# Expert layer with sorted slots: gates and ranks of four tiles sooner, gate products of 16 columns, the list product ahead of the last dense one, six gather buffers

## The chip, the cores and the metric

One core of a Trainium2 chip runs the whole program. The metric is device time in microseconds (us).

## The reference, cut to what matters

A decoder block over 16 x 64 = 1024 tokens of width 512: self-attention, cross-attention, and a layer of eight experts, each followed by a residual sum and a layer norm. The change is about the third part:

```python
def ffn(x, W_gate, b_gate, W_e, b_e):          # 8 experts, each 512 x 512
    logits = x @ W_gate + b_gate
    _, top_idx = top_k(logits, 2)
    y_all = relu(einsum('bsd,edh->bseh', x, W_e) + b_e)
    return take_along_axis(y_all, top_idx[..., None], axis=2).mean(axis=2)
x = layernorm(x + ffn(x, ...))
```

## The kernel before

The 1024 tokens are eight tiles of 128. Every matrix product of float32 values is made of three: each operand is split into a high part (a copy rounded by ScalarE) and a low part (what is left, by DVE or GpSimd), and `products` (L63) adds low by high, high by low and high by high (lines 66, 67, 68).

`cross_attention` (L1086) runs 16 steps, written out at both ends and looped between. Its SP streams weights through five of the eight places of `raw`; near the end it loads the experts 4, 2 and 3 (`CROSS_E`) and stores the rows of tiles 1 to 3 to a scratch tensor `xd` in DRAM. In its last step DVE takes statistics and norms of tiles 0 to 3 (`nt2.invert`, L73 to L83), TensorE turns them, and they are split.

`experts` (L1619) is a block of its own; an engine goes through its list in program order, and semaphores join the lists.

- Tiles 4 to 7 are normalized, turned (`turn_late`, L1789) and split. `gates(t)` multiplies tile t by the gate weights: 4 chunks x 3 products of 8 columns into the bank `GT`. The gate weights `wg` are loaded and split at the start of this block.
- `choose` (L1952 to L1962) compares all logits of all eight tiles pairwise, ranks them, and marks the two best experts of each token; `count` (L1967) sums the marks over tiles, and two products with `mat` (L1847, L1848), waiting for `counted`, sum over rows. `number` (L1976 to L1986) gives each token of tiles 1 to 7 a slot in a list sorted by expert, 21 slot tiles of 128 rows; `mark` (L1991 to L2000) fills `found` and `places`; `owners` names each slot tile's expert.
- The list product (L1854, 14 float32 products of 42 columns, two records each) makes of `places` and `found` the row numbers, and `lists` (L2014 to L2017) turns them into the indices `x_at` and `y_at`.
- Tile 0 doesn't go through the list: it is multiplied by all eight experts (`dense`), five of them ahead of the slots (`FRONT`) and three behind them (`BACK`). Each dense item is 12 products of 512 columns on TensorE, a bias addition on DVE (`bias_of`, L1938), a relu on ScalarE (L1878), and an addition to tile 0's rows on GpSimd (`add`, L2082).
- Five experts (`LOADED`) come as 20 units of 256 KB through five places of `raw` (`RING`): SP loads unit m (L1738) once the low part of unit m - 5 is made; ScalarE makes the high part (L1874), GpSimd three low parts of four (L2076), DVE the fourth (`weights_lo`, L1933: units 3, 7, 11, 15, 19).
- Slot s: GpSimd gathers 128 rows of `xd` (L2086, an indirect DMA) into one of three buffers, which are the places 0 to 2 of `raw`, so that the first gather waits for the low parts of the last units; TensorE turns them (`turn_slots`, L1816), ScalarE and DVE split them (L1883, L1945), TensorE multiplies (`slots`, 12 products with the weights of the slot's expert), then bias, relu, and an indirect scatter to `yd` (L2091). Before `scatter(s)` GpSimd issues `gather(s + 3)`, which waits until slot s has been turned.
- At the end SP reads `yd` back (L1770) once all slots are scattered; GpSimd and DVE add the two rows of each token (L2114, L2058), and the layer norm follows.

The order of TensorE in the middle:

```python
dense(0, FRONT[0])
pe.wait_ge(wg_lo, 1)
gates(1); turn_late(4); turn_late(5); gates(2)
turn_late(6); turn_late(7); gates(3); gates(0)
for t in LATE: gates(t)
dense(1, FRONT[1]); dense(2, FRONT[2])
# two sums (numbered), dense(3), dense(4), list product (listed)
```

and of DVE: split of the late tiles, `weights_lo(0)`, `bias_of(0)`, `choose`, `count`, `bias_of(1)`, `number`, `mark`, `weights_lo(1)`, `owners`, `bias_of(2)`, `weights_lo(2)`, `lists`, `bias_of(3)`, `weights_lo(3)`, `weights_lo(4)`, `slots_lo(0)`, `bias_of(4)`, and then slot by slot.

Of the kernel before, what the change touches and what calls it, by code (L numbers as in the profile page):

```python
# [11 lines left out]
F32 = mybir.dt.float32  # L12
F32R = mybir.dt.float32r
I32 = mybir.dt.int32
ALU = mybir.AluOpType
# [22 lines left out]
CROSS_E, FRONT, BACK = (4, 2, 3), (4, 2, 3, 5, 6), (0, 1, 7)  # L38
# [1047 lines left out]
def cross_attention(nc, top, nt, nt2, w_q, w_kv, w_d, causal_bias, w_e):  # L1086
# [6 lines left out]
    with ExitStack() as ctx:  # L1093
# [73 lines left out]
        def _(sp):  # L1167
# [9 lines left out]

            stream(0)
# [160 lines left out]
        def _(act):  # L1339
# [111 lines left out]
            experts_hi(0)  # L1451
            step(2 * G - 1, G - 1, 1, more=False)

        @block.vector
        def _(dve):
# [57 lines left out]
            def step(s, hf, first=False, more=True):  # L1513
# [105 lines left out]
def experts(nc, top, nt, nt_out, w_gate, b_gate, w_e, b_e, before, table, sums, out):  # L1619
# [5 lines left out]
    with ExitStack() as ctx:  # L1625
# [18 lines left out]
        wg_raw = sb("wg_raw", [P, C, E])  # L1644
        wg = split("wg", [P, C, E])
        bg = sb("bg", [P, E])
        be = sb("be", [P, E * D])
        pred = sb("pred", [P, E, E])
        tab = sb("tab", [P, sum(TABLE.values())])
        mat = sb("sums", [P, 2, P])  # L1650
# [46 lines left out]
        g_in, be_in, tab_in = sem("g_in"), [sem("be_in0"), sem("be_in1")], sem("tab_in")  # L1697
        wg_hi, wg_lo = sem("wg_hi"), sem("wg_lo")
        gated, chosen, counted, numbered = sem("gated"), sem("chosen"), sem("counted"), sem("numbered")
        hot, listed, rows_listed, experts_listed = sem("hot"), sem("listed"), sem("rows_listed"), sem("experts_listed")  # L1700
        gathered = [sem(f"gathered{i}") for i in range(3)]
# [31 lines left out]
        def _(sp):  # L1733
# [48 lines left out]
        def _(pe):  # L1782
# [29 lines left out]
            def turn_slots(s):  # L1812
                pe.wait_ge(gathered[s % 3], 16 * (s // 3) + 16)
                wait(pe, s_lo, s - 1)
                for c in range(C):
                    last = nc.tensor.transpose(T[s % 2][:, c * P:(c + 1) * P], gathered_x[s % 3][:, c * P:(c + 1) * P],  # L1816
# [27 lines left out]
            dense(2, FRONT[2])  # L1844
# [5 lines left out]
            dense(3, FRONT[3])  # L1850
            dense(4, FRONT[4])
# [4 lines left out]
            last.then_inc(listed, 1)  # L1856
# [363 lines left out]
```

## Time and profile before

| | |
|---|---|
| median of 3 runs | 961.5 us (959.0 to 962.22) |
| the profiled execution's own time | 961.46 us |
| its span | 959.7 us |
| its mean granted clock | 0.945 |
| PE busy | 878.4 us, 92% of the span |
| DVE, ACT, POOL busy | 509.5, 415.8, 408.6 us |
| moved | 66.75 MB |

The span runs from the first to the last instruction; the time is that of the whole execution. PE is TensorE, DVE VectorE, ACT ScalarE, POOL GpSimd and SP the engine that issues plain DMAs. The granted clock is a share of TensorE's full 2.4 GHz: 1.00 is full, 0.50 is 1.2 GHz. Records of products overlap, since they are pipelined, so the distance of two starts says what one costs. The experts' block begins at about 780 us.

### The profile page before, as it was taken

The page shows a single profiled execution, that of the slowest core. Times are in us where ns is not written, and L with a number is a line of the kernel's source. Part 1 is how long each engine was busy: PE and PEld are TensorE (multiplying, and loading weights), DVE is VectorE, ACT ScalarE, POOL GpSimd, SP SyncE. Part 2 cuts the span into 40 slices and gives each one's busy share as a digit, 9 for nine tenths or more (in the row PEclk, how much of TensorE's full clock was granted, in tenths as well). Part 3 has the DMA queues.
Part 4 walks back from the last instruction along what each step waited for, and adds up shares of the span by engine and source line. Part 5 has one row for each costly group of instructions (what it writes and reads, how often), then busy time and mean ns, then how long its engine had stood idle before and what let it go on. Part 6 is the DMA issues. An engine that isn't in the chain of part 4 may idle for free. (4 is left out here: it accounts for less than half of the span.)

```text
span 959.7 us, 14117 instructions
## 1 busy us (share of the span) xinstructions
PE 878.4 (92%) x4944; PEld 717.6 (75%) x4944; DVE 509.5 (53%) x882; ACT 415.8 (43%) x775; POOL 408.6 (43%) x403
## 2 busy tenths in 40 slices
PE   7699999998999999999999999999999689589970
PEld 5588887886788888888888888888887579467750
DVE  6988889785433534434443443453443754524327
ACT  5666667844533442443433434345244422233321
POOL 4777778860513313403403402412422614365543
PEclk9799999999999999999999999999999785779995
DMA  9231110311301101101201201201301144334453
GB/s 314 59 122 33 34 34 23 89 24 57 88 23 45 45 23 44 44 22 44 59 6 44 66 0 44 66 0 44 98 0 45 58 135 160 88 111 143 148 182 120
DMA packets 32477, 66.75 MB, mean 70 GB/s; under 512 B 4656, under 2 KB 4912, under 8 KB 32176
## 3 DMA queue, kind: packets, MB, share of 16 engines
q1 hardware_dynamic: 29072, 55.14, 18.6%
q0 software_dynamic: 3360, 11.01, 3.5%
q8 instruction: 27, 0.44, 0.2%
q14 instruction: 18, 0.15, 0.0%
HBM read 52.51 MB, written 9.44 MB: 65 GB/s over the span
## 5 line engine op out<-in xcount | busy, mean ns | idle before, releaser
L66 PE MATMUL cR<-room_hi,room_lo 128*128 128x512 f32 x496 | 195.1, 393 | 1.5 <-DVE k_lo L1458 1.5
L68 PE MATMUL cR<-room_hi 128*128 128x512 f32 x496 | 193.6, 390 | 0.0
L67 PE MATMUL cR<-room_lo,room_hi 128*128 128x512 f32 x496 | 193.5, 390 | 0.0
L1576 POOL TENSOR_TENSOR room_lo<-raw,room_hi 128x512 fp32r<-128x512 f32 x60 | 75.7, 1296 | 119.2 <-ACT room_hi L1354 119.2
L1581 POOL TENSOR_TENSOR c_probs<-c_probs,c_mx 128x1024 f32<-128x1024 f32 x16 | 30.5, 1909 | 194.7 <-DVE c_mx L1497 194.7
L1458 DVE TENSOR_TENSOR room_lo<-cR,room_hi 128x512 fp32r<-128x512 f32 x60 | 41.5, 691 | 128.2 <-ACT room_hi L1360 128.2
L66 PEld LDWEIGHTS cR<-room_hi,room_lo 128*128 128x128 f32 x496 | 93.4, 188 | 21.0 <-issue 1.9
L68 PEld LDWEIGHTS cR<-room_hi 128*128 128x128 f32 x496 | 93.4, 188 | 19.5
L67 PEld LDWEIGHTS cR<-room_lo,room_hi 128*128 128x128 f32 x496 | 93.5, 188 | 18.8
L1360 ACT ACTIVATE room_hi<-cR 128x512 fp32r<-128x512 f32 x60 | 35.9, 598 | 131.3 <-PE cR L68 131.3
L1511 DVE TENSOR_TENSOR x_tok<-cR,x_tok 128x512 f32<-128x512 f32 x64 | 44.1, 689 | 43.6 <-PE cR L68 43.3
L1458 DVE TENSOR_TENSOR room_lo<-cO,room_hi 128x512 fp32r<-128x512 f32 x64 | 41.2, 686 | 44.6 <-ACT room_hi L1401 44.6
L1384 ACT ACTIVATE scores_t<-cS 64x256 f32<-64x256 f32 x128 | 48.4, 378 | 6.9 <-PE cS L68 5.1
L1584 POOL TENSOR_TENSOR c_probs<-c_probs,c_den 128x1024 f32<-128x1024 f32 x16 | 30.5, 1905 | 47.8 <-DVE c_den L1505 47.8
L66 PE MATMUL cR<-room_hi,wkv_lo 128*128 128x512 f32 x120 | 49.8, 415 | 0.5 <-DVE room_lo L1458 0.5
L68 PE MATMUL cR<-room_hi,wkv_hi 128*128 128x512 f32 x120 | 47.0, 392 | 0.0
L67 PE MATMUL cR<-room_lo,wkv_hi 128*128 128x512 f32 x120 | 47.0, 392 | 0.0
L1389 ACT ACTIVATE c_probs<-c_probs 128x1024 f32<-128x1024 f32 x16 | 17.0, 1061 | 68.1 <-POOL c_probs L1581 68.1
L2076 POOL TENSOR_TENSOR room_lo<-raw,room_hi 128x512 fp32r<-128x512 f32 x15 | 20.5, 1397 | 54.7 <-ACT room_hi L1874 54.7
L1401 ACT ACTIVATE room_hi<-cO 128x512 fp32r<-128x512 f32 x64 | 34.8, 595 | 17.5 <-PE cO L1278 17.5
L1354 ACT ACTIVATE room_hi<-raw 128x512 fp32r<-128x512 f32 x60 | 32.8, 621 | 17.6 <-PE cR L68 17.6
L66 PE MATMUL eF<-room_hi,wkv_lo 128*128 x84 | 35.8, 426 | 2.5 <-issue 1.0
(290 smaller groups left out, 2123.5 us busy)
## 6 DMA issues: line engine op xcount, KB each, us to landing
raw<-in_w_q SPq DMA_DIRECT2D x32, 256.0 KB, 2.9
raw<-in_w_d SPq DMA_DIRECT2D x32, 256.0 KB, 2.9
raw<-in_w_e SPq DMA_DIRECT2D x20, 256.0 KB, 4.9
room_hi<-room_hi SPq DMA_DIRECT2D x32, 128.0 KB, 2.3
raw<-in_w_kv SPq DMA_DIRECT2D x16, 256.0 KB, 2.9
raw<-in_w_qkv SPq DMA_DIRECT2D x12, 256.0 KB, 5.2
raw<-in_w_e SPq DMA_DIRECT2D x3, 1024.0 KB, 5.2
x_tok<-in_x_rows SPq DMA_DIRECT2D x1, 2048.0 KB, 11.5
```

What stands on the lines that cost most here:

```text
L66: nc.tensor.matmul(out, ll, rh, start=start, stop=False)
L67: nc.tensor.matmul(out, lh, rl, start=False, stop=False)
L68: return nc.tensor.matmul(out, lh, rh, start=False, stop=stop)
L1354: nc.scalar.activation(dst, src, ACT.Copy).then_inc(w_hi, 1)
L1360: nc.scalar.activation(q[0][:, :, h, :], R[h % 2][:, :].rearrange("p (t s) -> p t s", s=S), ACT.Copy).then_inc(q_hi, 1)
L1384: last = nc.scalar.activation(st[rows, t, :], SC[t % 2][rows, b * 256:(b + 1) * 256], ACT.Copy)
L1401: nc.scalar.activation(out_cols(ot[0], u, b), O[b][:, :].rearrange("p (t h s) -> p t h s", t=2, h=HG), ACT.Copy).then_inc(o_hi, 1)
L1458: return nc.vector.tensor_tensor(dst, src, hi.bitcast(F32), ALU.subtract).then_inc(done, 1)
L1511: nc.vector.tensor_tensor(row, R[t % 2][:, :], row, ALU.add).then_inc(y_added, 1)
L1576: nc.gpsimd.tensor_tensor(dst, raw[:, n, :], hi.bitcast(F32), ALU.subtract).then_inc(w_lo, 1)
L1581: nc.gpsimd.tensor_tensor(v2, v2, mx[:].unsqueeze(2).broadcast_to([P, 4 * TH, S]), ALU.subtract).then_inc(shifted, 1)
L1584: nc.gpsimd.tensor_tensor(v2, v2, den[:].unsqueeze(2).broadcast_to([P, 4 * TH, S]), ALU.mult).then_inc(probs_done, 1)
```

## The change

- The small tables, the gate weights, and their split move into `cross_attention`: five DMAs ahead of its weight stream, ScalarE's copy after `experts_hi(0)`, DVE's subtraction in the last step ahead of `nt2.invert`.
- High and low gate weights lie side by side, `[P, C, 2E]`. A tile's gates are 4 x 2 products: high rows by 16 columns, low rows by the 8 high columns; DVE adds the two halves.
- TensorE starts with the gates of tiles 0 to 3, then turns tiles 4 to 7, then the first dense item, then their gates. `choose` and `count` work on four tiles at a time.
- The dense item of expert 6 moves behind the slots; the list product stands ahead of the last dense item in front. In SP's list the first bias row moves behind the first five units, the two others behind unit 15.
- Six gather buffers: three in `places`, three in `raw`. The first three gathers no longer wait for the last two units.
- ScalarE makes units 8 to 15 once four tiles are gated; before, units 8 to 11 waited for all eight and units 12 to 19 for the ranks.

```diff
-CROSS_E, FRONT, BACK = (4, 2, 3), (4, 2, 3, 5, 6), (0, 1, 7)
+CROSS_E, FRONT, BACK = (4, 2, 3), (4, 2, 3, 5), (6, 0, 1, 7)
...
+            sp.dma_start(top["wg_raw"][:], w_gate).then_inc(top["tab_in"], 16)
+            sp.dma_start(top["bg"][:], b_gate.to_broadcast([P, E])).then_inc(top["tab_in"], 16)
+            sp.dma_start(top["pred"][:], before).then_inc(top["tab_in"], 16)
+            sp.dma_start(top["tab"][:], table).then_inc(top["tab_in"], 16)
+            sp.dma_start(top["mat"][:].rearrange("p n q -> p (n q)"), sums).then_inc(top["tab_in"], 16)
             stream(0)
...
             experts_hi(0)
+            act.wait_ge(top["tab_in"], 80)
+            nc.scalar.activation(top["wg"][:, :, 0:E], top["wg_raw"][:], ACT.Copy).then_inc(top["wg_hi"], 1)
             step(2 * G - 1, G - 1, 1, more=False)
...
                 if not more:
+                    dve.wait_ge(top["wg_hi"], 1)
+                    nc.vector.tensor_tensor(top["wg"][:, :, E:], top["wg_raw"][:], top["wg"][:, :, 0:E].bitcast(F32),
+                                            ALU.subtract).then_inc(top["wg_lo"], 1)
                     nt2.invert(dve, EARLY)
...
-        gathered_x = [raw[:, i, :] for i in range(3)]
+        gathered_x = [flat_places[:, i * D:(i + 1) * D] for i in range(3)] + [raw[:, i, :] for i in range(3)]
+        RX = len(gathered_x)
...
-            sp.dma_start(wg_raw[:], w_gate).then_inc(g_in, 16)
-            bias_row(2, 5, be_in[0])
             for m in range(RING):
                 load(m)
-            sp.dma_start(bg[:], b_gate.to_broadcast([P, E])).then_inc(tab_in, 16)
-            sp.dma_start(pred[:], before).then_inc(tab_in, 16)
-            sp.dma_start(tab[:], table).then_inc(tab_in, 16)
-            sp.dma_start(mat[:].rearrange("p n q -> p (n q)"), sums).then_inc(tab_in, 16)
+            bias_row(2, 5, be_in[0])
...
+            for m in range(2 * C, 4 * C):
+                load(m)
             bias_row(5, E, be_in[1])
-            for m in range(2 * C, 3 * C):
-                load(m)
             bias_row(0, 2, be_in[1])
-            for m in range(3 * C, UNITS):
+            for m in range(4 * C, UNITS):
                 load(m)
...
             def gates(t):
                 pe.wait_ge(nt.lo, t + 1)
+                hi, lo = nt.cols(0, t), nt.cols(1, t)
                 for c in range(C):
-                    last = products(nc, GT[:, t * E:(t + 1) * E], [nt.cols(part, t)[:, c, :] for part in range(2)],
-                                    [a[:, c, :] for a in wg], start=(c == 0), stop=(c == C - 1))
+                    nc.tensor.matmul(GT[:, t * 2 * E:(t + 1) * 2 * E], hi[:, c, :], wg[:, c, :], start=(c == 0), stop=False)
+                    last = nc.tensor.matmul(GT[:, t * 2 * E:t * 2 * E + E], lo[:, c, :], wg[:, c, 0:E], start=False,
+                                            stop=(c == C - 1))
                 last.then_inc(gated, 1)
...
+            pe.wait_ge(top["wg_lo"], 1)
+            for t in range(TH):
+                gates(t)
+            for t in LATE:
+                turn_late(t)
             dense(0, FRONT[0])
-            pe.wait_ge(wg_lo, 1)
-            gates(1)
-            turn_late(4)
-            turn_late(5)
-            gates(2)
-            turn_late(6)
-            turn_late(7)
-            gates(3)
-            gates(0)
             for t in LATE:
                 gates(t)
             dense(1, FRONT[1])
-            dense(2, FRONT[2])
...
-            dense(3, FRONT[3])
-            dense(4, FRONT[4])
+            dense(2, FRONT[2])
             pe.wait_ge(hot, 1)
...
             last.then_inc(listed, 1)
+            dense(3, FRONT[3])
...
-            act.wait_ge(g_in, 16)
-            nc.scalar.activation(wg[0][:], wg_raw[:], ACT.Copy).then_inc(wg_hi, 1)
-            weights_hi(range(0, 2))
+            weights_hi(range(0, 1))
             act.wait_ge(nt.shifted, 1)
...
-            weights_hi(range(2, 2 * C))
-
-            act.wait_ge(gated, NT)
-            weights_hi(range(2 * C, 3 * C))
+            weights_hi(range(1, 2 * C))
+
+            act.wait_ge(gated, TH)
+            weights_hi(range(2 * C, 4 * C))
             act.wait_ge(chosen, 1)
             for i in range(2):
                 relu(i, outs[i], share[:, FRONT[i]:FRONT[i] + 1])
-            weights_hi(range(3 * C, UNITS))
+            act.wait_ge(gated, NT)
+            weights_hi(range(4 * C, UNITS))
...
-            dve.wait_ge(wg_hi, 1)
-            v.tensor_tensor(wg[1][:], wg_raw[:], wg[0][:].bitcast(F32), ALU.subtract).then_inc(wg_lo, 1)
+            choose(range(TH))
             nt.split_lo(dve, LATE, LATE_BANKS)
+            count(range(1, TH))
             weights_lo(0)
+            choose(LATE)
+            count(LATE)
             dve.wait_ge(be_in[0], 16)
             bias_of(0, FRONT[0])
-            choose()
-            count()
-            bias_of(1, FRONT[1])
             number()
             mark()
+            bias_of(1, FRONT[1])
             weights_lo(1)
             owners()
-            bias_of(2, FRONT[2])
             weights_lo(2)
             lists()
+            bias_of(2, FRONT[2])
...
             def gather(s):
-                wait(pool, turned, s - 2)
+                wait(pool, turned, s - RX + 1)
...
+            for s in range(3):
+                gather(s)
             wait_lo(pool, UNITS - 2)
             wait_lo(pool, UNITS - 1)
-            gather(0)
-            gather(1)
-            gather(2)
+            for s in range(3, RX):
+                gather(s)
             for i in range(NF):
                 add(i, outs[i % 2], i)
             pool.wait_ge(rows_listed, 2)
             for s in range(NS):
-                if s + 3 < NS:
-                    gather(s + 3)
+                if s + RX < NS:
+                    gather(s + RX)
                 scatter(s)
```

`choose(ts)` does the comparisons of before on the tiles `ts`, after two additions (low half and bias, then high half) instead of one; `count(ts)` sums the marks of those tiles.

## Rows read from the trace of the kernel before

**Rows 1.** The chain of waits; columns: start us, us, what

```profile
824.72 4.34 DMA raw<-in_w_e
...
839.09 1.15 POOL raw L2086
...
840.55 3.57 DMA raw<-x_rows_scratch,x_at
```

**Rows 2.** Windows, the slot stage; PE, PEld, DVE, ACT, POOL busy, PEclk, DMA share, GB/s

```profile
850.60:925.00 74.40, 70.11 (x333) 55.17 (x332) 28.21 (x41) 22.48 (x40) 37.47 (x39) 1.00 0.41 135
```

**Rows 3.** Timeline, PE's transposes of gathered rows (L1816) in the slot stage

```profile
850.68 0.60 PE L1816 MATMUL eT<-ident,raw 128*128 128x128 f32 x4
...
872.32 0.60 PE L1816 MATMUL eT<-ident,raw 128*128 128x128 f32 x4
...
875.53 0.60 PE L1816 MATMUL eT<-ident,raw 128*128 128x128 f32 x4
...
915.52 0.60 PE L1816 MATMUL eT<-ident,raw 128*128 128x128 f32 x4
```

**Rows 4.** Timeline, POOL: last additions of the dense items and first of the rows back

```profile
928.77 1.28 POOL L2082 TENSOR_TENSOR x_tok<-raw,x_tok 128x512 f32<-128x512 f32 x1 [1.44 <-ACT raw L1878]
...
931.48 1.26 POOL L2082 TENSOR_TENSOR x_tok<-raw,x_tok 128x512 f32<-128x512 f32 x1 [1.43 <-ACT raw L1878]
...
933.06 9.93 POOL L2114 TENSOR_TENSOR x_tok<-room_hi,x_tok 128x512 f32<-128x512 f32 x7 [0.31 <-DMA room_lo<-y_rows_scratch]
```

**Rows 5.** Timeline, SP and ScalarE at the start of cross-attention

```profile
223.42 0.43 SPq L1176 DMA_DIRECT2D raw<-in_w_q  x1
...
239.23 2.18 ACT L1354 ACTIVATE room_hi<-raw 128x512 fp32r<-128x512 f32 x4
```

**Rows 6.** Timeline, DVE in cross-attention's last step

```profile
758.74 1.27 DVE L73 TENSOR_SCALAR ln_mv<-ln_mv 128x4 f32<-128x4 f32 x1
...
762.49 0.16 DVE L82 SCALAR_TENSOR_TENSOR ln_tmp<-ln_tmp,ln_mv 128x4 f32<-128x4 f32 x1
```

**Rows 7.** Timeline, PE: start of the experts' stage, gate products, dense products

```profile
780.65 0.47 PE L66 MATMUL eF<-room_hi,k_lo 128*128 128x512 f32 x1 [1.12 <-PEq L1093]
...
785.29 0.25 PE L68 MATMUL eG<-wg_hi,room_hi 128*128 128x8 f32 x1
...
785.40 0.25 PE L66 MATMUL eG<-wg_hi,room_lo 128*128 128x8 f32 x1
...
807.92 0.35 PE L68 MATMUL eG<-wg_hi,room_hi 128*128 128x8 f32 x1
...
808.14 0.77 PE L66 MATMUL eF<-room_hi,k_lo 128*128 128x512 f32 x1
...
812.98 0.46 PE L68 MATMUL eF<-room_hi,k_hi 128*128 128x512 f32 x1
```

**Rows 8.** Timeline, DVE and POOL from the ranks to the numbering

```profile
808.58 0.69 DVE L1956 TENSOR_TENSOR places<-logits 128x512 f32<-128x512 f32 x1
...
809.02 4.76 POOL L2076 TENSOR_TENSOR room_lo<-raw,room_hi 128x512 fp32r<-128x512 f32 x3 [9.26 <-ACT room_hi L1874]
...
809.18 1.77 DVE L1957 TENSOR_TENSOR places<-logits 128x512 f32<-128x512 f32 x1
...
815.39 1.38 DVE L1967 TENSOR_TENSOR ahead<-ahead,mine 128x8 f32<-128x8 f32 x7
...
824.01 0.68 DVE L1933 TENSOR_TENSOR room_lo<-raw,room_hi 128x512 fp32r<-128x512 f32 x1
```

**Rows 9.** DMA issues by line: KB each, median us to landing

```profile
be<-in_b_e SPq DMA_DIRECT2D x2, 768.0 KB, 6.1
...
be<-in_b_e SPq DMA_DIRECT2D x1, 512.0 KB, 7.4
```

**Rows 10.** Timeline, PE: a dense product after a pause, and the list product

```profile
824.84 0.76 PE L66 MATMUL eF<-room_hi,k_lo 128*128 128x512 f32 x1 [4.55 <-DVE room_lo L1933]
...
830.09 3.25 PE L1854 MATMUL eG<-found,places 128*128 128x42 f32 x28
```

More of the change, by code:

```diff
@@ L1083, in split_lo, with cross_attention @@
                                          ALU.subtract).then_inc(self.lo, 1)
-def cross_attention(nc, top, nt, nt2, w_q, w_kv, w_d, causal_bias, w_e):
+def cross_attention(nc, top, nt, nt2, w_q, w_kv, w_d, causal_bias, w_e, w_gate, b_gate, before, table, sums):
     with ExitStack() as ctx:
@@ L1616, with experts @@
 TABLE = {"tiles": TS, "starts": NS + 1, "nth": NS, "places": P, "rows": 2 * TS, "dest": 2 * TS, "spare": NS}
-def experts(nc, top, nt, nt_out, w_gate, b_gate, w_e, b_e, before, table, sums, out):
+def experts(nc, top, nt, nt_out, w_e, b_e, out):
     with ExitStack() as ctx:
@@ L1640, in experts @@
         xs = [a[:] for a in top["wkv"]]
-        gathered_x = [raw[:, i, :] for i in range(3)]
         pre = [top["v_cols"][:], raw[:, 5, :]]
         outs = [raw[:, i, :] for i in (6, 7, 3, 4)]
-        wg_raw = sb("wg_raw", [P, C, E])
-        wg = split("wg", [P, C, E])
-        bg = sb("bg", [P, E])
+        wg, bg, pred, tab, mat = [top[name] for name in ("wg", "bg", "pred", "tab", "mat")]
         be = sb("be", [P, E * D])
-        pred = sb("pred", [P, E, E])
-        tab = sb("tab", [P, sum(TABLE.values())])
-        mat = sb("sums", [P, 2, P])
         logits, rank = sb("logits", [P, NT, E]), sb("rank", [P, NT, E])
@@ L1696, in experts @@
         we_hi, we_lo, we_lo_dve = sem("e_we_hi"), sem("e_we_lo"), sem("e_we_lo_dve")
[L1697 to L1698 removed]
+        be_in = [sem("be_in0"), sem("be_in1")]
         gated, chosen, counted, numbered = sem("gated"), sem("chosen"), sem("counted"), sem("numbered")
         hot, listed, rows_listed, experts_listed = sem("hot"), sem("listed"), sem("rows_listed"), sem("experts_listed")
[L1701 removed]
+        gathered = [sem(f"gathered{i}") for i in range(RX)]
         turned, s_hi, s_lo = sem("s_turned"), sem("s_hi"), sem("s_lo")
@@ L1812, in turn_slots @@
             def turn_slots(s):
-                pe.wait_ge(gathered[s % 3], 16 * (s // 3) + 16)
+                pe.wait_ge(gathered[s % RX], 16 * (s // RX) + 16)
                 wait(pe, s_lo, s - 1)
                 for c in range(C):
-                    last = nc.tensor.transpose(T[s % 2][:, c * P:(c + 1) * P], gathered_x[s % 3][:, c * P:(c + 1) * P],
+                    last = nc.tensor.transpose(T[s % 2][:, c * P:(c + 1) * P], gathered_x[s % RX][:, c * P:(c + 1) * P],
                                                ident[:])
@@ L1964, in count, with choose @@
-            def count():
-                for t in range(TS):
-                    last = v.tensor_tensor(ahead[:, t + 1, :], ahead[:, t, :], mine[:, t, :], ALU.add)
-                    if t < TS - 1:
+            def choose(ts):
+                a, b, n = ts[0], ts[-1] + 1, len(ts)
+                parts = GT[:, 0:2 * NT * E].rearrange("p (t k e) -> p t k e", t=NT, k=2)
+                rows, wins, even = logits[:, a:b, :], beats[:, a:b], ties[:, a:b]
+                dve.wait_ge(gated, b)
+                chain.link(v.tensor_tensor(rows, parts[:, a:b, 1, :], bg[:].unsqueeze(1).broadcast_to([P, n, E]), ALU.add))
+                chain.link(v.tensor_tensor(rows, parts[:, a:b, 0, :], rows, ALU.add))
+                own = rows.unsqueeze(3).broadcast_to([P, n, E, E])
+                other = rows.unsqueeze(2).broadcast_to([P, n, E, E])
+                v.tensor_tensor(wins, other, own, ALU.is_gt)
+                chain.link(v.tensor_tensor(even, other, own, ALU.is_equal))
+                chain.link(v.tensor_tensor(even, even, pred[:].unsqueeze(1).broadcast_to([P, n, E, E]), ALU.mult))
+                chain.link(v.tensor_tensor(wins, wins, even, ALU.add))
+                chain.link(v.tensor_reduce(rank[:, a:b, :], wins, AX.X, ALU.add))
+                if a == 0:
+                    v.tensor_scalar(share[:], rank[:, 0, :], 1.5, 0.5, ALU.is_lt, ALU.mult).then_inc(chosen, 1)
+                    a = 1
+                chain.link(v.tensor_scalar(mine[:, a - 1:b - 1, :], rank[:, a:b, :], 1.5, None, ALU.is_lt))
@@ L1969, in count @@
+            def count(ts):
+                for t in ts:
+                    last = v.tensor_tensor(ahead[:, t, :], ahead[:, t - 1, :], mine[:, t - 1, :], ALU.add)
+                    if t < NT - 1:
                         chain.link(last)
-                last.then_inc(counted, 1)
+                    else:
+                        last.then_inc(counted, 1)
             def number():
@@ L2044, in _ @@
             slots_lo(0)
[L2045 removed]
+            bias_of(3, FRONT[3])
             dve.wait_ge(experts_listed, 1)
@@ L2153, in program @@
                        io["alibi"], io["head_rows"], io["ctx_cols"], io["w_q"], io["w_kv"])
-        cross_attention(nc, top, ln1, ln2, io["w_q"], io["w_kv"], io["w_d"], io["causal"], io["w_e"])
-        experts(nc, top, ln2, ln3, io["w_gate"], io["b_gate"], io["w_e"], io["b_e"], io["before"], io["tables"],
-                io["sums"], out)
+        top.update({
+            "wg_raw": ctx.enter_context(nc.sbuf_tensor("wg_raw", [P, C, E], F32)),
+            "wg": ctx.enter_context(nc.sbuf_tensor("wg", [P, C, 2 * E], F32R)),
+            "bg": ctx.enter_context(nc.sbuf_tensor("bg", [P, E], F32)),
+            "pred": ctx.enter_context(nc.sbuf_tensor("pred", [P, E, E], F32)),
+            "tab": ctx.enter_context(nc.sbuf_tensor("tab", [P, sum(TABLE.values())], F32)),
+            "mat": ctx.enter_context(nc.sbuf_tensor("sums", [P, 2, P], F32)),
+        })
+        cross_attention(nc, top, ln1, ln2, io["w_q"], io["w_kv"], io["w_d"], io["causal"], io["w_e"], io["w_gate"],
+                        io["b_gate"], io["before"], io["tables"], io["sums"])
+        experts(nc, top, ln2, ln3, io["w_e"], io["b_e"], out)
 def tables(np):
```

22 lines of the change are left out of this document (3 added, 19 removed).

## The prediction, made before the changed kernel ran

> **What bounds the kernel now.** I read the chain of waits first, then the windows, then the timelines of PE, DVE and POOL. The change leaves the long cross-attention stage almost alone; all that it moves lies after 780 us. In the chain, look at what stands between the counting of tokens and the first gathered row: a weight load that SP starts at 824.72, the first gather on POOL at 839.09, its landing after 840.55 [rows 1]. So the slot stage begins when the last eight weight quarters have gone through load, ScalarE's copy and the low halves, 14.4 us after SP was let go; TensorE has nothing to do at the end of that. From 850.6 to 925 PE is busy 70.1 of 74.4 us at a full granted clock [rows 2], and yet each slot takes more than its work: the transposes of slots 2 and 20 start at 850.68 and 915.52, 64.84 us for 18 slots, 3.60 each, where two that wait for nothing stand 3.21 apart [rows 3]. Every third one waits for its gather. Last comes the tail: POOL's additions of the dense items end at 932.74, and its first addition of rows that came back starts at 933.06, after only 0.31 us of waiting for its transfer [rows 4]. POOL and the transfer are done together there, and what makes either later makes the end later.
>
> All sums are against the profiled execution: span 959.7, time 961.46, which is 0.04 below the median of the runs, so nothing is corrected.
>
> **Part by part.** Loads moved to the start of cross-attention: five small issues stand ahead of its weight stream. SP issued its fifth early weight at 223.42, and ScalarE reads the first at 239.23 [rows 5]. Five issues at 0.43, or twice that for strided ones, are 2 to 4 us against some 12 of cover: nothing. Without that cover it would be those 2 to 4.
>
> Gate weights split in cross-attention: ScalarE's part is smaller than a 0.55 us copy and lies in a wait of that engine. DVE's part stands in front of the row statistics on which TensorE waits. There a tiny operation takes 1.27 us at 758.74 while POOL makes low halves, and 0.16 at 762.49 once POOL is done [rows 6]. One more slow one takes the place of the third slow one, so about +0.2; bounds 0.16 and 1.27.
>
> Gates: 64 products instead of 96, since high and low gate weights share one of 16 columns. Each costs its weight load: starts stand 0.11 apart while the clock is full (785.29, 785.40) and 0.22 at half (807.92 to the next at 808.14) [rows 7]. That 16 columns cost what 8 do I take from the list product, whose 42 columns take 3.25/28 = 0.12 at a full clock [rows 10]. The first four tiles start where PE starts, 780.65, with weights ready: 32 x 0.11 = 3.5 to 32 x 0.22 = 7.0; at 785.40 the clock was still full, and soon after it was not, so part of them will run at either: I take the middle, 5.3: 785.9. Sixteen transposes, bounded by the same weight load, 3.5: 789.4. The first dense product at half clock: the twelve from 808.14 stand 0.43 apart until the clock is back at 812.98 [rows 7], 5.1: 794.5. Gates of the other four, 3.5 to 7.0, taken 5.0: 799.5, where before they end at 808.14. The late tiles' low halves, four splits behind DVE's first ranks, should be there by some 792, in time.
>
> Ranks: DVE ranks the first four tiles while TensorE turns the late ones. Left behind the last gates is half of it. A 128x512 comparison takes 0.69 alone and 1.77 while POOL runs its three low halves (809.02, 4.76) [rows 8]. At half width I estimate 0.42 for each of four comparisons and the reduction, with two small additions and a threshold 2.9; four counts at 0.2 (1.38 for seven), 0.8: 3.7 in all. But ScalarE no longer holds units 8 to 11 back until all gates are done, so POOL has three of them for just this stretch: up to three operations wait 0.8 each, +2.4. I take the upper value, as the same neighbours collided before: counted at 805.7 instead of 816.77. The Trainium skill (SBUF — State Buffer, on the shared port pair) says that a DVE operation with two SBUF inputs and a GpSimd one that reads SBUF exclude each other for a whole instruction, while a reduction never contends. By that rule the order of arrival decides, and without a collision the sum would be 2.4 us lower; the 1.77 agrees.
>
> Numbering and marking: 7.24 us from the end of the counts to DVE's low half at 824.01 [rows 8]. No weight can keep POOL busy there, because unit 12's buffer needs unit 7's low half, which DVE makes only after marking. Two bias additions now lie around it: the first hides beside PE's sums, the second (0.7) does not. So 805.7 + 7.24 + 0.7 + 0.7 for the low half = 814.3: SP is released 10.4 us sooner than at 824.72. The list product moves ahead of the last dense one, off this path: it starts at about 812.6 after a pause of some 4 us, and after a pause of 4.55 the clock was half [rows 10]; 28 x 0.22 = 6.2, done at 819, some 9 us before POOL asks for the list. The dense product behind it, another 5.1, ends before 825.
>
> Stream to the gather: before, 14.4. Two bias rows (768 and 512 KB) now lie between unit 15 and unit 16. They landed 6.1 and 7.4 us after issue [rows 9]. They are issued about 3 us after unit 12 and so land by 10.4; the last unit is issued only when unit 14 has its low half, 8 to 9 after unit 12. Most of it overlaps: I take +1.0, with 0 and, were they one after another with half of it hidden, +4.4 as bounds. The first three gathers no longer wait for unit 19's low half (up to -1.5), since they go to the place table. First gather at 839.09 - 10.4 + 1.0 = 829.7, 9.4 sooner.
>
> Six gathers at once: POOL issues three more (1.3 each) before it adds the dense items, and ScalarE's copy of slot 1 stands behind two relus that wait for those additions. The transposes of slot 2, and slot 1's products right behind them, began at 850.68 [rows 3], 11.6 after the first gather at 839.09; I get 12.1: +0.5 (0 to 2). With three buffers each third slot paid; with six none should: 18 x (3.60 - 3.21) = -7.0. POOL's load per slot, a gather and a scatter at 1.3 each, is 2.6 of 3.2, so it does not take over.
>
> Tail: a fourth dense item after the slots. The additions stand 2.71 apart [rows 4], so POOL's end moves 2.7 later against the slots, while the transfer still arrives 0.3 after the old end: +2.4.
>
> Sum: +0.2 - 9.4 + 0.5 - 7.0 + 2.4 = -13.3, so 961.46 - 13.3 = 948.2.
>
> **Rivals.** (A) Six buffers gain nothing, because something else, such as the scatters' buffers, holds a slot at 3.60: -6.3, 955.2. For it: the return of four scatter buffers is unchanged. Against it: slots that do not wait for a gather run at 3.21. 0.10. (B) The front gains nothing: the bias rows sit in the load stream for their whole 13.5 us, with what follows behind them. Then the first gather is at 829.7 + 12.5 = 842.2: +0.2 + 3.1 + 0.5 - 7.0 + 2.4, 960.7, no change; it is also the case in which "sooner" is not sooner. Against it: loads and bias rows overlapped before. 0.05. (C) Slower: the clock. TensorE rests before slot 0 and now again for a microsecond before slot 1. Should the clock stay at half through the first slots, each costs 12 x (0.43 - 0.23) + 4 x 0.11 = 2.8 more. Five such slots eat the gain; eight give +22.4, 970.6. Against it: it came back 4.8 us after the dense product at 808.14 began [rows 7], and pauses of a microsecond at every third slot never took it away [rows 2]. 0.03. The forecast's own case: 0.80. The last 0.02 is for neither.
>
> **The numbers.** The likeliest case gives 948.2. Its own bounds: both gate groups at a full clock (-3.3), no collision (-2.4), a quicker stream (-1.5 to -2.5) make 940 to 941; both at half (+3.7), the stream at +4.4 instead of +1.0 and slot 1 at +2 make 956.8. Not all fall together, so I give 943.5 to 956, which takes in A. Within 0.3% (2.9 us, about what a measurement can tell) counts as the same. Faster: the forecast and A with part of the rest, 0.91. Same: 0.05. Slower: 0.04.
>
> **What would show it.** First gate product at 780.7 and the last near 799.5; counts done at 803 to 807; SP's unit 12 at 812 to 816; first gather near 830 (later by 4 or more: the bias rows); transposes of slots 3.2 apart with no wait for a transfer; four items after the slots, and POOL's first addition of returned rows waiting for POOL itself, not for the transfer. A comparison of 128x256 near 0.4 or near 1.3 decides the collision. Wrong would be: transposes still 3.6 apart (A), a granted clock below full after the second slot (C), or a gap ahead of the first gather as long as before.

## The result and the profile after

The changed kernel takes 945.75 us in the median of 4 runs (944.2 to 947.2), the kernel before 961.86 beside it: ratio 0.984, 95% interval 0.981 to 0.986, so 16.1 us faster (forecast 13.3). The profiled execution has a span of 944.0 (time 945.8), against 959.7: 15.7 less. Where those went, from one landmark to the next, in the two profiles:

| stretch | before | after | change | forecast |
|---|---|---|---|---|
| to the start of the experts' block (SP's first issue in it) | 780.60 | 780.76 | +0.2 | +0.2 |
| from there to the first gather | 58.49 | 47.25 | -11.2 | -9.4 |
| first gather to the transposes of slot 2 | 11.59 | 10.44 | -1.2 | +0.5 |
| slot 2 to slot 20 | 64.84 | 59.14 | -5.7 | -7.0 |
| slot 20 to the first addition of returned rows | 17.54 | 19.82 | +2.3 | +2.4 |
| the rest | 26.64 | 26.59 | 0.0 | 0 |

Busy time of the engines hardly says it. First part of the page after:

```profile
PE 863.5 (91%) x4912; PEld 705.9 (75%) x4912; DVE 515.5 (55%) x891; ACT 416.1 (44%) x775; POOL 407.0 (43%) x403
```

PE is busy 14.9 us less than the 878.4 of before: 32 gate products fewer, and more of the rest at a full clock. That the span fell by about as much doesn't say why; PE still has its pauses in front. The slot stage, in the windows (columns as in [rows 2]):

```profile
838.40:910.00 71.60, 70.37 (x346) 57.91 (x345) 29.66 (x43) 24.25 (x44) 38.96 (x39) 1.00 0.41 135
```

In [rows 2] PE was busy for 94% of such a stretch, here for 98%: it now sets the pace of the slots itself. PE's timeline shows where it did not, and the clock in the front:

```profile
782.53 0.36 PE L1798 MATMUL eG<-wg,room_hi 128*128 128x16 f32 x1
782.74 0.35 PE L1799 MATMUL eG<-wg,room_lo 128*128 128x8 f32 x1
...
786.37 1.97 PE L1790 MATMUL eT<-ident,x_tok 128*128 128x128 f32 x8
...
789.51 0.48 PE L66 MATMUL eF<-room_hi,k_lo 128*128 128x512 f32 x1
...
792.33 0.17 PE L1798 MATMUL eG<-wg,room_hi 128*128 128x16 f32 x1
...
810.47 6.20 PE L1851 MATMUL eG<-found,places 128*128 128x42 f32 x28 [6.28 <-DVE places L2002]
...
838.45 0.60 PE L1819 MATMUL eT<-ident,places 128*128 128x128 f32 x4
840.27 0.50 PE L66 MATMUL eF<-room_hi,wkv_lo 128*128 x1 [1.23 <-DVE wkv_lo L1942]
...
843.14 0.60 PE L1819 MATMUL eT<-ident,raw 128*128 128x128 f32 x4
...
897.59 0.60 PE L1819 MATMUL eT<-ident,places 128*128 128x128 f32 x4
```

The gate products begin 0.11 apart and stand 0.21 apart from 782.53 on (782.53, 782.74): the clock halved there. The twelve products of the first dense item take 2.8 us (789.51 to 792.33), 0.23 each, so it was back. It fell once more behind the late gates: the second dense item, off the path to the ranks, starts its products 0.43 apart from 796.55 to 799.53. From the third slot's transposes to the next stand 4.69 us, with a wait of 1.23 for slot 1's low half; from 843.14 to 897.59 are 17 slots at 3.20.

DVE's timeline, from the cross-attention's last step to the low half that lets SP go:

```profile
758.77 1.25 DVE L1543 TENSOR_TENSOR wg<-wg_raw,wg 128x32 fp32r<-128x32 f32 x1
759.95 1.28 DVE L73 TENSOR_SCALAR ln_mv<-ln_mv 128x4 f32<-128x4 f32 x1
...
762.48 0.16 DVE L81 TENSOR_TENSOR ln_tmp<-ln_rstd 128x4 f32<-128x4 f32 x1
...
794.80 1.72 DVE L1930 TENSOR_TENSOR room_lo<-raw,room_hi 128x512 fp32r<-128x512 f32 x1
...
796.88 1.06 DVE L1955 TENSOR_TENSOR places<-logits 128x256 f32<-128x256 f32 x1
797.86 0.41 DVE L1956 TENSOR_TENSOR places<-logits 128x256 f32<-128x256 f32 x1
...
799.89 0.77 DVE L1968 TENSOR_TENSOR ahead<-ahead,mine 128x8 f32<-128x8 f32 x4
...
801.41 0.22 DVE L1978 TENSOR_TENSOR over<-eS,tab 128x56 f32<-128x56 f32 x1
...
802.67 1.00 DVE L1985 SCALAR_TENSOR_TENSOR slot<-slot,mine 128x56 f32<-128x56 f32 x1
803.71 0.21 DVE L1986 TENSOR_REDUCE at<-slot 128x7 f32<-128x56 f32 x1
...
804.07 0.79 DVE L1988 TENSOR_TENSOR at<-both,at 128x7 f32<-128x7 f32 x1
804.89 1.50 DVE L1993 TENSOR_TENSOR places<-at,tab 128x308 f32<-128x308 f32 x1
...
810.33 0.68 DVE L1935 TENSOR_TENSOR raw<-eF,be 128x512 f32<-128x512 f32 x1
810.93 0.68 DVE L1930 TENSOR_TENSOR room_lo<-raw,room_hi 128x512 fp32r<-128x512 f32 x1
```

And POOL's:

```profile
802.30 3.75 POOL L2077 TENSOR_TENSOR room_lo<-raw,room_hi 128x512 fp32r<-128x512 f32 x3 [4.65 <-ACT room_hi L1872]
...
828.01 1.15 POOL L2087 DMA_INDIRECT places<-x_rows_scratch,x_at  x1 [0.17 <-issue]
...
835.44 5.56 POOL L2083 TENSOR_TENSOR x_tok<-raw,x_tok 128x512 f32<-128x512 f32 x4
...
917.41 9.93 POOL L2116 TENSOR_TENSOR x_tok<-room_hi,x_tok 128x512 f32<-128x512 f32 x7
```

Read the two side by side. Of the late ranks one comparison of 256 columns takes 1.06, the next 0.41, the four counts 0.77: they went nearly undisturbed. Just before them it was otherwise: POOL makes low halves from 790.99 to 797.65, and beside them the three counts of the first tiles take 2.91 (from 791.85; 1.38 for seven in [rows 8]) and DVE's low half of unit 3 takes 1.72 (0.68 at 810.93). So DVE turned to the late gates at 796.44, 0.48 after the last of them ended (795.96), where it is 0.04 behind the gates of the first four tiles (786.51 to 786.55). But POOL makes three low halves from 802.30, and within them DVE needs 1.00, 0.79 and 1.50 for three operations that take 0.22, 0.17 and 0.48 undisturbed. From the start of the numbering (801.41) to the end of marking (810.33) are 8.92 us; before it was 6.50 (817.51 to 824.01). The low half at 810.93 is the one that SP waits for. At the end POOL runs from its last addition of a dense item (916.20, 1.26) straight into the returned rows, with no wait.

The stream to the first gather, in SP's timeline and in the chain of waits:

```profile
796.55 16.85 SPq L1744 DMA_DIRECT2D raw<-in_w_e  x8
813.44 0.91 SPq L1747 DMA_DIRECT2D be<-in_b_e  x2
814.39 4.72 SPq L1744 DMA_DIRECT2D raw<-in_w_e  x4
```

```profile
814.39 8.50 DMA raw<-in_w_e
822.97 0.64 ACT room_hi L1872
823.68 1.18 POOL room_lo L2077
```

Unit 12 is issued at 811.64 (824.72 before, [rows 1]); the chain goes through unit 16, issued right behind the bias rows, 8.50 us to landing, then ScalarE, then POOL, then the gather: 16.4 us in all, where it was 14.4.

### The profile page after: what moved, and what is told of

The parts are those of the page before. It is cut to its first block and busy times, and to the rows that moved or that the text cites. A ratio compares the mean times of both kernels' runs of the same rounds, so it can differ in the third digit from the quotient of the medians.

```text
span 944.0 us, 14066 instructions
## 1 busy us (share of the span) xinstructions
PE 863.5 (91%) x4912; PEld 705.9 (75%) x4912; DVE 515.5 (55%) x891; ACT 416.1 (44%) x775; POOL 407.0 (43%) x403
## 5 line engine op out<-in xcount | busy, mean ns | idle before, releaser
L1518 DVE TENSOR_TENSOR x_tok<-cR,x_tok 128x512 f32<-128x512 f32 x64 | 44.1, 689 | 43.9 <-PE cR L68 43.6
L921 POOL TENSOR_TENSOR probs<-probs,mx 128x1024 f32<-128x1024 f32 x16 | 31.3, 1958 | 14.0 <-DVE mx L679 14.0
```

What stands on the lines that cost most here:

```text
L921: nc.gpsimd.tensor_tensor(v, v, mx[:, half(f)].unsqueeze(2).broadcast_to([P, NH // 2, S]), ALU.subtract).then_inc(shifted, 1)
L1518: nc.vector.tensor_tensor(row, R[t % 2][:, :], row, ALU.add).then_inc(y_added, 1)
```

## The experiments

Each run started from the changed kernel unless said otherwise, and ran beside the kernel before on the same chip (960.5, 958.9 and 959.4 for runs 1 to 4, 5 to 8 and 9 to 12). The block began anywhere from 777.8 to 785.1 in these profiles, though no run changes anything ahead of it but what the change itself moved there; so lengths are taken from its start. Each length is from one profiled execution, while the median is of all runs. "Numbering" runs from its first operation to the end of marking.

| run | median | ratio (95%) | block to first gather | numbering | slots 2 to 20 | block to end |
|---|---|---|---|---|---|---|
| before | 961.86 | 1 | 58.5 | 6.5 | 64.8 | 179.1 |
| changed | 945.75 | 0.984 (0.981-0.986) | 47.3 | 8.9 | 59.1 | 163.2 |
| 1 six buffers alone | 954.87 | 0.994 (0.991-0.997) | 55.3 | 6.5 | 61.3 | 171.8 |
| 2 three buffers | 951.91 | 0.992 (0.989-0.994) | 46.2 | 8.1 | 64.7 | 168.8 |
| 3 bias rows sooner | 941.55 | 0.979 (0.973-0.985) | 43.6 | 8.5 | 59.3 | 159.5 |
| 4 low halves sooner | 940.23 | 0.979 (0.973-0.984) | 39.9 | 11.4 | 62.2 | 157.7 |
| 5 five dense in front | 945.72 | 0.985 (0.981-0.989) | 46.8 | 8.7 | 61.6 | 163.5 |
| 6 96 gate products | 953.86 | 0.993 (0.990-0.996) | 50.9 | 6.5 | 58.7 | 166.9 |
| 7 ranks at once | 948.96 | 0.991 (0.988-0.994) | 49.3 | 6.5 | 58.0 | 165.4 |
| 8 runs 3, 4, 5 together | 936.80 | 0.976 (0.972-0.980) | 37.1 | 8.5 | 60.0 | 151.9 |
| 9 changed, again | 945.06 | 0.985 (0.981-0.989) | 46.0 | 7.8 | 58.0 | 162.0 |
| 10 POOL held back | 947.05 | 0.987 (0.983-0.991) | 47.1 | 6.5 | 59.2 | 163.1 |
| 11 early additions | 941.54 | 0.981 (0.978-0.985) | 43.1 | 15.1 | 58.4 | 157.5 |
| 12 the same, four in front | 939.66 | 0.978 (0.974-0.982) | 44.0 | 14.7 | 57.7 | 157.9 |

**1. Six buffers alone**, in the kernel before.

```diff
-gathered_x = [raw[:, i, :] for i in range(3)]
+gathered_x = [flat_places[:, i * D:(i + 1) * D] for i in range(3)] + [raw[:, i, :] for i in range(3)]
+RX = len(gathered_x)
...
-                if s + 3 < NS:
-                    gather(s + 3)
+                if s + RX < NS:
+                    gather(s + RX)
```

> The kernel before with six gather buffers and nothing else of the change; all gathers still wait for the last two low halves. Theory (distance of the buffers paid for every third slot): transposes of the slots 3.21 apart instead of 3.60, -7.0 us; slot 1 begins up to 1 later, since POOL issues six gathers before it adds five dense items; first gather still at 839.1. Total 955 to 956. Rival (something else holds a slot, such as the four scatter buffers): 3.60 stays, 961 to 963.

Its slots 2 to 20 took 61.3. Transposes of slots 2 and 3 in its timeline of PE:

```profile
844.36 0.60 PE L1817 MATMUL eT<-ident,places 128*128 128x128 f32 x4
...
851.23 0.60 PE L1817 MATMUL eT<-ident,raw 128*128 128x128 f32 x4
```

One gap of 6.87, and then 17 of 3.20 each (slot 20 is turned at 905.67): the buffers end the wait in every third slot, but POOL now issues six gathers before its five additions, and ScalarE copies slot 1 only behind a relu that waits for them. PE waits 1.83 for slot 1's low half at 846.79 and then makes eight products at half the clock, and 3.7 of the 7 us go there. The front differs by 3 us in this run with nothing changed in it: PE's clock fell later, 9.5 us after the block's start (at about 787.3) instead of 5.3 (at 785.9), and its last gate product ended 24.9 us after the block's start instead of 27.5.

**2. Three buffers** in the changed kernel.

```diff
-gathered_x = [flat_places[:, i * D:(i + 1) * D] for i in range(3)] + [raw[:, i, :] for i in range(3)]
+gathered_x = [flat_places[:, i * D:(i + 1) * D] for i in range(3)]
```

> The changed kernel with three gather buffers, all in the place table; everything else as changed. Theory: 3.60 per slot comes back, +7.0, less 0.3 for a sooner slot 1: 952 to 953, first gather still at 828. Rival (the earlier front, not the buffers, had made the slots faster): 946.

Two of its later transposes, on PE:

```profile
898.93 0.66 PE L1819 MATMUL eT<-ident,places 128*128 128x128 f32 x4 [0.47 <-DMA places<-x_rows_scratch,x_at]
...
902.94 0.60 PE L1819 MATMUL eT<-ident,places 128*128 128x128 f32 x4
```

The wait for the gather is back, 64.7 us for 18 slots as before, and the block is 5.5 longer. The six buffers are worth 5.6 us of slots in the new order, and 3.5 in the old one (run 1); the distance of 3.60 was the gathers' doing, not the scatters'.

**3. The bias rows** ahead of unit 12, not of unit 16.

```diff
-            for m in range(2 * C, 4 * C):
+            for m in range(2 * C, 3 * C):
                 load(m)
             bias_row(5, E, be_in[1])
             bias_row(0, 2, be_in[1])
-            for m in range(4 * C, UNITS):
+            for m in range(3 * C, UNITS):
```

> The changed kernel with the last two bias rows issued between unit 11 and unit 12, in the time in which SP waits for unit 7's low half. Theory (1.25 MB of bias rows ahead of unit 16 lengthen the stream from 14.4 to 16.4): first gather 16.4 -> 14.4 after unit 12's issue, at 826.0, total 943.7. Rival (the stream is set by five buffers and POOL's halves, the rows flow beside it): first gather stays within 0.5 of 828.0, total 945.7.

Its chain of waits:

```profile
813.91 4.17 DMA raw<-in_w_e
...
821.19 1.08 POOL room_lo L2077
...
825.60 1.15 POOL places L2087
```

The weight unit on the chain, here unit 14, lands 4.17 us after issue instead of 8.50, and unit 12 to first gather takes 12.5 us instead of 16.4. Two broadcast rows of 768 and 512 KB in front of a weight unit cost 3.9, far more than I had charged.

**4. DVE's low halves of units 7 and 11 sooner**, which are what SP waits for.

```diff
             count(LATE)
+            weights_lo(1)
             dve.wait_ge(be_in[0], 16)
             bias_of(0, FRONT[0])
             number()
+            weights_lo(2)
             mark()
             bias_of(1, FRONT[1])
-            weights_lo(1)
             owners()
-            weights_lo(2)
```

> The changed kernel with DVE's low half of unit 7 right behind the counts and that of unit 11 ahead of the marking. Theory (marking holds SP back, and so the stream, the first gather and all behind it): unit 12 issued near 801.5 instead of 811.6, POOL's low halves collide with numbering and marking and cost 1 to 5, the list becomes the bound, first gather near 819 to 821, total 936 to 939. Rival (collisions eat it: each of some nine DVE operations waits 0.8 to 1.2): list ready 8 later, first gather 825 to 828, total 943 to 946.

The first gather comes 7.3 us sooner, although the numbering takes 2.5 longer for the low half inside it and new collisions. The bound has moved. Its timeline of DVE, the list's row numbers:

```profile
819.24 0.18 DVE L2016 CAST x_at<-eG 128x21 int32<-128x21 f32 x1 [4.71 <-PE eG L1851]
```

DVE waits 4.71 for the list product, and the first gather is issued at 819.71, right behind. So the stream was no longer the last to come; the list was, by little: POOL's low halves had been done for 1.08 when the indices came. Of the 7.3 the end keeps 5.5: with the additions no sooner, PE waits 2.71 for slot 1's low half at 832.19, and its next products run at half the clock (0.43 apart) until 835.6. The gap from slot 2 to slot 3 is 7.75.

**5. Five dense items in front**, as before the change.

```diff
-FRONT, BACK = (4, 2, 3, 5), (6, 0, 1, 7)
+FRONT, BACK = (4, 2, 3, 5, 6), (0, 1, 7)
```

> The changed kernel with expert 6's dense item back in front, behind expert 5's: five items ahead of the slots, three behind. Theory (the fourth item behind the slots costs the tail 2.3, and TensorE has over 10 us of rest ahead of the first gathered row to do it in): POOL's first addition of returned rows waits for the transfer again, tail -2.3; POOL's fifth addition delays slot 1 by 1.3 to 1.5; net -1, 944.5 to 945. Rival (the item behind the slots is free, and the fifth addition in front costs): 947.

Its POOL:

```profile
838.44 6.96 POOL L2085 TENSOR_TENSOR x_tok<-raw,x_tok 128x512 f32<-128x512 f32 x5
...
921.14 9.94 POOL L2118 TENSOR_TENSOR x_tok<-room_hi,x_tok 128x512 f32<-128x512 f32 x7 [0.42 <-DMA room_lo<-y_rows_scratch]
```

At the end POOL waits 0.42 for the rows again and that stretch takes 17.55 instead of 19.82; in front the fifth addition makes the additions 6.96 long instead of 5.56, and the gap behind slot 2 grows from 4.69 to 7.08. Behind PE's wait of 2.05 for slot 1's low half, eight products run at half the clock. The one pays for the other: 945.72 against 945.75, though the intervals of these medians leave room for a difference of some us either way.

**6. 96 gate products** of 8 columns in the changed order.

```diff
-nc.tensor.matmul(GT[:, t * 2 * E:(t + 1) * 2 * E], hi[:, c, :], wg[:, c, :], start=(c == 0), stop=False)
+nc.tensor.matmul(GT[:, t * 2 * E:t * 2 * E + E], hi[:, c, :], wg[:, c, 0:E], start=(c == 0), stop=False)
+nc.tensor.matmul(GT[:, t * 2 * E:t * 2 * E + E], hi[:, c, :], wg[:, c, E:], start=False, stop=False)
```

> The changed kernel with three products of 8 columns per chunk again, 96 in all instead of 64, one logits addition less. Theory (a gate product costs its weight load, 0.11 at a full and 0.21 at half clock, and all of them lie on the path to the ranks): 32 more, half at each clock, +5, less 0.2: first gather near 833, total 950 to 951. Rival (the product of 16 columns costs as much as two of 8, or the gates are hidden): 946.

The last gate product ends 20.6 us after the block's start instead of 15.1, 5.5 later: 32 products more, 32 x 0.11 to 0.22 = 3.5 to 7.0. Only 3.6 of it reach the first gather; most of the rest is the numbering, which takes 6.5 instead of 8.9, since POOL's low halves are over when it comes.

**7. Ranks at once**, for all eight tiles behind the last gates.

```diff
-            choose(range(TH))
             nt.split_lo(dve, LATE, LATE_BANKS)
-            count(range(1, TH))
             weights_lo(0)
-            choose(LATE)
-            count(LATE)
+            choose(range(NT))
+            count(range(1, NT))
```

> The changed kernel with one ranking of all eight tiles behind the last gates instead of two of four. Theory (half of the comparisons and three counts leave the path): counts end 6.0 to 6.5 after the last gate product instead of 4.8, up to two collisions more; +1.5 to +3, total 947.5 to 949. Rival (the first ranking ahead of the late splits and its slow counts cost what the second saves): 945 to 946.

Its DVE, a comparison and the counts:

```profile
798.29 0.68 DVE L1956 TENSOR_TENSOR places<-logits 128x512 f32<-128x512 f32 x1
...
801.47 4.30 DVE L1968 TENSOR_TENSOR ahead<-ahead,mine 128x8 f32<-128x8 f32 x7
```

A comparison is 0.68 instead of 0.41, and the seven counts take 4.30, where 1.38 stands in [rows 8]: now they are what POOL's three low halves (801.25 to 805.15) fall on, and the numbering behind them is undisturbed, 6.5. From the first ranking operation to the last count are 8.8 us instead of 4.2. Splitting the ranks wins 4.6 there and 2.1 at the first gather; the collision, which falls on the one or the other, makes the difference.

**8. Runs 3, 4 and 5 together**, and ScalarE's copy of slot 1 ahead of the relus that wait for POOL.

```diff
             slots_hi(0)
+            slots_hi(1)
             for i in range(2, NF):
```

> The changed kernel with four edits: low halves of units 7 and 11 sooner (as in e4), bias rows between unit 11 and unit 12 (as in e3), five dense items in front (as in e5), and ScalarE's copy of slot 1 ahead of the relus that wait for POOL. Theory: the list is the bound of the first gather, near 819, so e3's gain isn't added to e4's; tail -2.3; slot 1 starts right behind slot 0, -1.5 to -4; total 934 to 937. Rival (the bias rows now push units 12 to 15 and POOL's halves into the marking, and what the list gains is lost): 938 to 941.

936.80 is the lowest median of all: 9 us below the changed kernel's, or 7 by the ratios to the kernel before beside each (0.976 against 0.984). Its block is 11 shorter than the changed one's. The first gather comes 37.1 us after the block's start. What holds it there is POOL, busy with six low halves from 811.09 to 820.35; and PE still waits 1.64 at 837.28 for slot 2's low half, whose copy stands behind relus that wait for the additions. This run has four edits; what the early copy of slot 1 is worth by itself, no run shows.

**9. The changed kernel again**, unchanged: 945.06.

> The changed kernel as it is, on the chip of the next three, to compare them with. Slots 3.20 apart, first gather 47 to 48 after the experts' first weight issue, 944 to 948.

Its block is 1.3 us shorter than in the first profile (numbering 7.8 instead of 8.9: POOL's first low half came 1.4 sooner and fell on less). Differences of the block of about 1 us between two kernels say nothing, and run 1, whose front is that of the kernel before, differed there by 3.

**10. POOL held back.** The third group of POOL's low halves waits until marking is done.

```diff
             for i in range(len(LOADED)):
+                if i == 2:
+                    pool.wait_ge(hot, 1)
                 weights_lo(i)
```

> The changed kernel with POOL waiting for the end of the marking before it makes the low halves of units 8 to 10. Theory (DVE operations with two SBUF inputs wait for whole POOL ones): from the first operation of the numbering to the end of the marking 6.6 us instead of 9.0, no single small operation over 0.3; unit 12 issued 2.4 sooner, but POOL's three halves now stand ahead of units 12 to 14, so the first gather gains at most 1; total 944 to 947. Rival (these DVE operations are slow for another reason, such as ScalarE or the DMAs into SBUF beside them): 9.0 stays.

Its DVE timeline:

```profile
806.11 0.22 DVE L1985 SCALAR_TENSOR_TENSOR slot<-slot,mine 128x56 f32<-128x56 f32 x1
...
806.72 0.17 DVE L1988 TENSOR_TENSOR at<-both,at 128x7 f32<-128x7 f32 x1
...
811.95 1.38 DVE L1930 TENSOR_TENSOR room_lo<-raw,room_hi 128x512 fp32r<-128x512 f32 x1
813.25 1.23 DVE L2007 TENSOR_TENSOR ends<-base,tiles 128x8 f32<-128x8 f32 x1
814.51 1.35 DVE L2008 TENSOR_TENSOR done_by<-ends,tab 1x168 f32<-1x168 f32 x1
```

With POOL silent, the same operations take 0.22 and 0.17 and the numbering is 6.5: the 2.4 us more are POOL's doing. No time was won, since POOL starts at 811.51 and falls on what comes next: a low half at 1.38, a tiny addition of 128x8 at 1.23, a comparison of one row at 1.35, each of 0.16 to 0.68 otherwise. Unit 16 goes out at 817.04, 33.4 us after the block's start; in the changed kernel 33.6.

**11. Early additions**: run 8, with relus and POOL's additions of dense items 0 and 1 ahead of its last six low halves, and the other three between the gathers.

```diff
             for i in range(len(LOADED)):
+                if i == 3:
+                    add(0, outs[0], 0)
+                    add(1, outs[1], 1)
                 weights_lo(i)
...
-            for i in range(NF):
+            for i in range(2, NF):
                 add(i, outs[i % 2], i)
+                gather(i + 1)
```

> e8 with the first two additions of dense items made in POOL's rest ahead of unit 12, the others between the gathers, the second bias addition ahead of the numbering. Theory (POOL, with six gathers and five additions in a row, holds slot 2's copy): the additions no longer stand between gather and slots, slots 0 to 3 stand 3.2 to 5 apart, the list 0.6 later; -2 to -3 against e8, total 933 to 935. Rival (POOL's work is only shifted ahead of the first gather): 937.

A miss: 941.54, 4.7 slower than run 8. Its DVE:

```profile
807.37 1.54 DVE L1997 TENSOR_TENSOR places<-at,tab 128x308 f32<-128x308 f32 x1
...
811.54 2.92 DVE L2003 TENSOR_TENSOR found<-places,tab 128x294 f32<-128x294 f32 x2
...
823.76 0.18 DVE L2020 CAST x_at<-eG 128x21 int32<-128x21 f32 x1 [4.23 <-PE eG L1851]
```

and its POOL:

```profile
801.90 3.77 POOL L2082 TENSOR_TENSOR room_lo<-raw,room_hi 128x512 fp32r<-128x512 f32 x3 [4.34 <-ACT room_hi L1873]
805.62 2.94 POOL L2088 TENSOR_TENSOR x_tok<-raw,x_tok 128x512 f32<-128x512 f32 x2
808.53 10.06 POOL L2082 TENSOR_TENSOR room_lo<-raw,room_hi 128x512 fp32r<-128x512 f32 x6
```

POOL runs without a rest from 801.90 to 818.59, and the numbering and marking take 15.1 us, 6.6 more than in run 8. The list, and with it the first gather, comes 6.0 later; the smoother slots (58.4 instead of 60.0) give back little of it. I had left out of account that the additions, too, are what DVE's numbering collides with.

**12. The same with four dense items in front**: 939.66.

> e11 with four dense items in front and four behind, as the change has it. Theory: the tail's 2.3 comes back, one POOL addition less in front gives 0 to 1.3 of it back: 934.5 to 937. Rival (POOL in front is still the bound): the same as e11 or faster.

The numbering takes 14.7 again, the block is 0.4 longer than in run 11, and the medians differ by less than the spread of run 12 (935.5 to 941.1). It doesn't decide between the two. Both blocks are about 6 us longer than run 8's; by the medians run 12 cannot be told from run 8, as their intervals overlap (0.974-0.982 and 0.972-0.980).

## Why the prediction was right, and where its steps were not

The likeliest case came true, and its time (948.2, range 943.5 to 956) was 2.5 us too high. That it came so close is in part luck: the clock gave 3.7 us more than forecast, and a collision in a place that the prediction had ruled out took 2.4 of them back. Step by step:

- **Small tables and the split in cross-attention** (+0.2): the fourth tiny operation takes 1.25 at 758.77 and the one that had been slow is fast (0.16 at 762.48). As forecast.
- **Gates.** Starts 0.11 and 0.21 apart, 16 columns at the price of 8; the first group took 5.4 us (5.3 forecast), and run 6 shows the 32 products' price. **Missed: the clock behind it.** I had the first dense product and part of the late gates at half. The clock was back by 789.5, right after the transposes; the dense product took 2.8 instead of 5.1, the late gates 3.5 instead of 5.0, and the gates end at 795.8 instead of 799.5.
- **Ranks.** The half-width comparisons cost what was estimated (0.41). **Missed: where POOL collides.** The three halves that I placed on the ranks fell on the numbering, where the prediction said "No weight can keep POOL busy there". That reasoned only from unit 12; units 8 to 10 were still under way, because ScalarE got them from the DMA at 801.59. Nor did the prediction see the collisions of the first tiles' counts and of unit 3's low half, which made DVE 0.4 late for the late gates. Gates to the end of the counts took 4.9 (6.2 forecast), the end of the counts to SP's release 11.0 (8.6 forecast): errors of opposite sign, together +1.1. Runs 7, 10 and 11 show that the collision goes where POOL's copies go, and what it costs.
- **SP let go** at 811.64 instead of 814.3: the 3.7 from the clock, less about 1 that ranks and numbering together took beyond the forecast.
- **Stream** (+1.0): it was +2.0, inside the bounds but mis-sized. Run 3 puts the bias rows at 3.9; the other 1.9 were won back somewhere in the stream. The prediction allowed up to 1.5 for the first three gathers no longer waiting for unit 19's low half. Before, that wait was the last, 1.45 at 839.09. In the changed kernel this low half is done at 826.72 (825.47, 1.25) and POOL's own last one at 827.83, so the first gather would not have waited for unit 19 in any case. Where the 1.9 came from stays open.
- **The list product** at half clock, 6.2, off the path: so it was (810.47 to 816.7), 11 us ahead of the first gather; run 4 shows that once SP is let go sooner, the list is the bound.
- **Slots.** Six buffers: every gap 3.20, as forecast. The sum of start and slots is -6.9, forecast -6.5, but divided otherwise: slot 2's transposes came 1.2 sooner, not 0.5 later (before, slot 0's twelve products ran at half the clock up to 850.28; after, the last six of them ran at full, from 836.98 on), and slot 1's products then waited for a copy that stands behind POOL's additions, which makes the one gap of 4.69. The prediction named that wait and put it one step too early.
- **Tail** (+2.4): +2.3, and POOL's, as said. Run 5 takes it away and pays as much in front: whether one dense item stands in front or behind makes no difference.
- **Rivals.** A (scatters hold the slots) falls with run 2 and the 3.20. B (the bias rows hold the stream for their whole 13.5) did not come: they cost 3.9. C (the clock stays at half) did not come: the granted clock is 1.00 from slot 2 on. Runs 1, 4 and 5 have a trace of it, eight products at half behind pauses of 1.83, 2.71 and 2.05; behind 1.23 in the changed kernel there were none.

## What to carry to other kernels

When a step is moved, ask of each engine not only what it waits for but what it will run beside at the new time: here one engine's stream of 1.3 us copies made small operations of the other three to five times as long, and the collision followed wherever the copies went. A load that a long chain waits for should not stand behind broadcast rows in the same queue; and after a bound is removed, look which other input of the same instruction came just before it (here the list, 11 us ahead in the changed kernel and last in run 4).

## What the runs showed of the hardware

DVE's small operations pay for POOL's whole ones: a `tensor_scalar` of 128x4 takes 1.28 at 759.95, where tiny ones take 0.16 once POOL is done, an addition of 128x7 0.79 instead of 0.17, while a reduction of the same data stays at 0.21 in the middle of POOL's stretch (803.71). The Trainium skill (SBUF — State Buffer, "Who interferes with whom") says that on trn2 a `tensor_reduce` never contends, that an operation with two SBUF inputs contends with a GpSimd one that reads SBUF, and that a `tensor_scalar` can contend; the rows shown here agree with each. Numbering and marking, some 16 operations, took 6.5 us alone, 8.9 beside three of POOL's low halves, and 15.1 (one low half of DVE's own among them) while POOL did not rest. I had known the price of one collision from [rows 8], not that a chain of short operations meets a new one at each step.

PE's clock fell at a different moment in runs whose code was the same up to there (at 785.9 in the profile before, 787.3 in run 1), and came back, in the changed kernel, during the sixteen transposes that begin at 786.37. In the kernel before, sixteen transposes also stood there, split up by gate products, and the clock stayed at half until 812.98. Nothing here decides why.
